# Cross-attention's parts turned and split earlier through a second bank, and the queue's reads, contexts and stores put in another order

## The edit

For cross-attention alone, the turns, the splits and the writes stand four to seven steps earlier. The first half of an item's turn goes into bank MB, which the routing and the sums use as well, so waits are added at the readers and writers of that bank. The six reads of the stack stand in three pieces of two at lags -15, -12 and -11 (before: three at -11 and three at -10), with rows of maxima between the first and the second. The next context's load stands ten steps later, and the store of a routed sequence three steps later. Some steps of the routing move by one.

```diff
-        RAW_AT, HI_AT, REST_AT, MID_AT, LO_AT = (-22, -18), (-21, -17), (-20, -16), (-18, -15), (-17, -14)
+        RAW_AT, HI_AT, REST_AT, MID_AT, LO_AT = (
+            ((-22, -18), (-28, -23)), ((-21, -17), (-27, -22)), ((-20, -16), (-26, -21)), ((-18, -15), (-25, -19)),
+            ((-17, -14), (-23, -18)))
...
+        def raw_bank(i, u):
+            return MB if i >= B and u == 0 else XB
+
-        WRITE_AT, READ_AT = (-16, -14, -13), (-11, -10)
-        STATS, AGGR, ROOT, NORM = (-54, -42), (-51, -41), (-49, -39), (-45, -32)
+        WRITE_AT, READ_AT = ((-16, -14, -13), (-21, -18, -17)), (
+            ((-11, ((0, 0), (0, 1), (0, 2))), (-10, ((1, 0), (1, 1), (1, 2)))),
+            ((-15, ((0, 0), (0, 1))), (-12, ((1, 0), (1, 1))), (-11, ((0, 2), (1, 2)))))
+        STATS, AGGR, ROOT, NORM = (-54, -43), (-51, -41), (-49, -39), (-45, -32)
...
         R_STATS, R_AGGR, R_ROOT, R_NORM, R_TURN, R_COPY, R_LOGITS, R_MAX, R_EXP, R_GATES, R_CHOSEN, R_WEIGHTS, R_RANK, R_FITS, R_VALUES, R_INDEX = (
-            ADDED + d for d in (1, 2, 3, 9, 11, 12, 15, 16, 17, 20, 22, 24, 25, 26, 27, 28))
+            ADDED + d for d in (1, 3, 4, 9, 12, 13, 15, 16, 18, 20, 22, 24, 25, 26, 27, 28))
...
-                    if (i := at(n, VALUES + 2, B, ITEMS - 2)) is not None:
+                    if (i := at(n, VALUES + 12, B, ITEMS - 2)) is not None:
                         load_ctx(i - B + 2)
...
-                    if (i := at(n, R_WEIGHTS + 1, B, ITEMS)) is not None:
+                    if (i := at(n, R_WEIGHTS + 4, B, ITEMS)) is not None:
                         store(i - B)
...
                     reach(eng, rest_made, 2 * i + u)
-                    if u == 0:
+                    if i >= B and u == 0:
+                        eng.wait_ge(v_copied, B)
+                        eng.wait_ge(sum_used, 2 * (i - 4) + 1)
+                        if i - 6 >= B:
+                            RD.wait(eng, "slot", i - 6 - B)
+                    else:
                         reach(eng, sum_used, 2 * (i - 4) + 2)
                     for j in range(4):
-                        ins = pe.transpose(XB[:, j * P:(j + 1) * P], raw_block(i, u, j), ident[:])
+                        ins = pe.transpose(raw_bank(i, u)[:, j * P:(j + 1) * P], raw_block(i, u, j), ident[:])
...
+                        if i + 3 >= B:
+                            eng.wait_ge(rest_made, 2 * min(i + 3, ITEMS - 1) + 1)
...
+                        eng.wait_ge(rest_made, 2 * min(i + 5, ITEMS - 1) + 1)
```

More of the change, by code:

```diff
@@ L306, in ctx_count @@
             return 16 * (b // 2 + 1)
-        RAW_AT, HI_AT, REST_AT, MID_AT, LO_AT = (-22, -18), (-21, -17), (-20, -16), (-18, -15), (-17, -14)
+        RAW_AT, HI_AT, REST_AT, MID_AT, LO_AT = (
+            ((-22, -18), (-28, -23)), ((-21, -17), (-27, -22)), ((-20, -16), (-26, -21)), ((-18, -15), (-25, -19)),
+            ((-17, -14), (-23, -18)))
         def split_at(n, lags):
             for u in range(2):
-                i = at(n, lags[u], 0, ITEMS)
+                i = prepared(n, (lags[0][u], lags[1][u]))
                 if i is not None:
                     yield i, u
-        WRITE_AT, READ_AT = (-16, -14, -13), (-11, -10)
-        STATS, AGGR, ROOT, NORM = (-54, -42), (-51, -41), (-49, -39), (-45, -32)
+        def raw_bank(i, u):
[4 more added lines that the diff above has]
+        STATS, AGGR, ROOT, NORM = (-54, -43), (-51, -41), (-49, -39), (-45, -32)
         XN_TURN = -42
@@ L398, in write_part, with read_parts @@
                         .then_inc(stk_st[i % 2], 16)
-                def read_parts(i, side):
-                    if side == 0:
+                def read_parts(i, reads):
+                    if reads[0] == (0, 0):
                         eng.wait_ge(stk_st[i % 2], 48 * (i // 2 + 1))
                         reach(eng, rescored, H * (i - 2))
-                    dst = (qT, kT)[side][i % 3]
-                    for c, two in enumerate((READ_Q, READ_K)[side]):
+                    for side, c in reads:
+                        dst = (qT, kT)[side][i % 3]
+                        two = (READ_Q, READ_K)[side][c]
                         src = stk[i % 2][two].rearrange("x (d a) n -> d x (a n)", d=D)
@@ L409, in read_parts @@
                         eng.dma_start(dst[c:DATA:3, :, :], src).then_inc(stacked[i % 3], 16)
-                    if side == 1 and i >= B:
+                    if reads[-1] == (1, 2) and i >= B:
                         b = i - B
@@ L413, in read_parts @@
                             eng.wait_ge(bias_copied, 1)
-                        eng.dma_start(dst[BIAS:TOP, :, :], biasT[3 * b:3 * b + 3, :].unsqueeze(1).to_broadcast([3, H, N]))\
+                        eng.dma_start(kT[i % 3][BIAS:TOP, :, :], biasT[3 * b:3 * b + 3, :].unsqueeze(1).to_broadcast([3, H, N]))\
                             .then_inc(stacked[i % 3], 16)
@@ L443, in _ @@
                         put_rows(*got)
-                    for i, side in once(n, READ_AT, 0, ITEMS):
-                        read_parts(i, side)
-                    for i, p in once(n, WRITE_AT, 0, ITEMS):
+                    for stage in range(2):
+                        for lag, reads in READ_AT[stage]:
+                            if (i := at(n, lag, stage * B, (stage + 1) * B)) is not None:
+                                read_parts(i, reads)
+                    for i, p in (*once(n, WRITE_AT[0], 0, B), *once(n, WRITE_AT[1], B, ITEMS)):
                         write_part(i, p)
-                    if (i := at(n, VALUES + 2, B, ITEMS - 2)) is not None:
+                    if (i := at(n, VALUES + 12, B, ITEMS - 2)) is not None:
                         load_ctx(i - B + 2)
@@ L663, in split_hi @@
                         reach(eng, stk_st[(i - 1) % 2], 48 * ((i - 1) // 2 + 1))
-                    a.activation(part_of(i, u, 0), XB[:].rearrange("p (j n) -> p j n", n=P), ACT.Copy).then_inc(hi_made, 1)
+                    a.activation(part_of(i, u, 0), raw_bank(i, u)[:].rearrange("p (j n) -> p j n", n=P), ACT.Copy).then_inc(hi_made, 1)
                 def split_mid(i, u):
@@ L921, in _ @@
                         reach(eng, lo_made, 2 * (i - 1) + u + 1)
-                        v.tensor_tensor(rem_of(u), XB[:].rearrange("p (j n) -> p j n", n=P), part_of(i, u, 0), ALU.subtract)\
-                            .then_inc(rest_made, 1)
+                        v.tensor_tensor(rem_of(u), raw_bank(i, u)[:].rearrange("p (j n) -> p j n", n=P), part_of(i, u, 0),
+                                        ALU.subtract).then_inc(rest_made, 1)
                     for i, tap in once(n, LEP_TAPS, 0, B):
```

## The computation

```python
x = x + _L0_attn_ref(_layernorm(x), w_qkv, b_qkv, w_lepe, b_lepe)
x = x + _L0_xattn_ref(ctx_2048, _layernorm(x), b, itok)
x = x + _L0_ffn_ref(_layernorm(x), wg, shared_w1, shared_w2, expert_w1, expert_w2)

def _L0_xattn_ref(memory, query, b, seq_len):
    k_mem, v_mem = jnp.split(memory, 2, axis=2)
    Q = _split_heads(query, 16) * 16 ** (-0.5)
    Kh, Vh = _split_heads(k_mem, 16), _split_heads(v_mem, 16)
    logits = jnp.einsum('bhqd,bhkd->bhqk', Q, Kh) + b
    valid = (jnp.arange(S)[None, :] < seq_len[:, 0:1]).astype(jnp.float32)
    logits = logits + MASK_VALUE * (1.0 - valid)[:, None, None, :]
    weights = softmax(logits, axis=-1)
    return merge_heads(jnp.einsum('bhqk,bhkd->bhqd', weights, Vh))
```

## Baseline

| | before |
|---|---|
| time, median of 3 | 1681.12 us (1680.13 to 1684.79) |
| profiled execution, its own time | 1685.59 us |
| its span | 1683.9 us |
| granted clock of TensorE, mean | 0.961 |
| TensorE matmul busy | 1524.3 us, 91% |
| VectorE busy | 855.9 us, 51% |
| ScalarE busy | 726.8 us, 43% |
| GpSimd busy | 892.3 us, 53% |

### One profiled run, no edit

How to read it: one execution, slowest core, us unless ns; L and a number is a source line. 1 busy time by engine, 2 the same in 40 slices (tenths; PEclk the granted TensorE clock), 3 DMA queues, 4 the chain that set the end, 5 groups by cost and what they waited for, 6 DMA issues and landing times. The chain is left out here.

```text
span 1683.9 us, 33537 instructions
## 1 busy us (share of the span) xinstructions
PE 1524.3 (91%) x11794; PEld 1256.7 (75%) x11794; DVE 855.9 (51%) x1935; ACT 726.8 (43%) x1467; POOL 892.3 (53%) x1191
## 2 busy tenths in 40 slices
PE   4799999988967888849999879999999999999996
PEld 2466666655544555528888779999999999999996
DVE  4899999997968989845343211111111111111111
ACT  3488888787867777723233111111111111111111
POOL 4666666632356666667777424444444444444443
PEclk9999999998989989969999989999999999999999
DMA  6443334356566775421111057777777777777774
GB/s 204 120 119 116 113 115 117 107 151 213 168 144 150 182 174 145 120 95 32 37 50 38 26 171 246 252 255 258 250 257 258 253 255 252 249 254 254 252 245 136
DMA packets 107985, 287.66 MB, mean 171 GB/s; under 512 B 28356, under 2 KB 84868, under 8 KB 93412
## 3 DMA queue, kind: packets, MB, share of 16 engines
q1 hardware_dynamic: 81252, 262.51, 47.5%
q0 software_dynamic: 26624, 23.76, 8.4%
HBM read 234.90 MB, written 49.82 MB: 169 GB/s over the span
## 5 line engine op out<-in xcount | busy, mean ns | idle before, releaser
L1327 POOL DMA_INDIRECT out<-yse,idx x128 | 184.8, 1444 | 365.4 <-DVE yse L1430 327.4
L809 DVE TENSOR_REDUCE nm<-bank 128x2 f32<-128x512 f32 x512 | 345.9, 684 | 60.4 <-PE bank L475 57.4
L1439 DVE TENSOR_TENSOR gTe<-bank,sge 128x480 f32<-128x480 f32 x128 | 84.2, 658 | 573.3 <-ACT sge L1415 573.3
L657 ACT ACTIVATE ex<-bank 128x512 f32<-128x512 f32 x512 | 299.9, 594 | 104.6 <-PE bank L512 100.9
L475 PE MATMUL bank<-kT,qT 99*128 99x256 bf16 x1024 | 207.3, 286 | 56.9 <-DMA kT<-biasT 40.8
L1415 ACT ACTIVATE sge<-bank 128x480 f32<-128x480 f32 x128 | 73.0, 570 | 391.8 <-PE bank L1370 391.8
L1370 PE MATMUL bank<-xgT,ew 128*128 128x160 f32 x1536 | 223.1, 302 | 9.1 <-DMA ew<-in_ew 8.1
L1370 PEld LDWEIGHTS bank<-xgT,ew 128*128 128x128 f32 x1536 | 212.8, 192 | 13.6 <-issue 12.0
L1370 PE MATMUL bank<-xgT,arena 128*128 128x160 f32 x1536 | 219.4, 300 | 0.8 <-DMA arena<-in_ew 0.8
L512 PE MATMUL bank<-qT,kT 102*128 102x256 bf16 x1024 | 205.6, 284 | 7.1 <-DMA qT<-nmT 3.8
L1370 PEld LDWEIGHTS bank<-xgT,arena 128*128 128x128 f32 x1536 | 211.2, 190 | 1.1 <-issue 1.0
(11 more groups left out here) (164 smaller groups left out, 2201.7 us busy)
## 6 DMA issues: line engine op xcount, KB each, us to landing
ew<-in_ew SPq DMA_DIRECT2D x32, 2304.0 KB, 8.6
arena<-in_ew SPq DMA_DIRECT2D x32, 2304.0 KB, 8.4
stk<-stg SPq DMA_DIRECT2D x96, 256.0 KB
qT<-stk SPq DMA_DIRECT2D x96, 256.0 KB
kT<-stk SPq DMA_DIRECT2D x96, 256.0 KB
cx<-in_ctx SPq DMA_DIRECT2D x16, 512.0 KB, 5.2
rows<-row SPq DMA_DIRECT2D x16, 320.0 KB
xt_dram<-xnT SPq DMA_DIRECT2D x16, 256.0 KB, 3.6
```

The lines of the kernel that those rows point to most:

```text
L657: a.activation(ex[:, h % (2 * G), :], bank[2 + h % 2][:], ACT.Exp, scale=float(D) ** -0.5)\
L809: v.tensor_reduce(nm[:, :, h], bank[h % 2][:].rearrange("p (t n) -> p t n", t=T), AX, ALU.max, negate=True).then_inc(max_found, 1)
L1327: pl.indirect_dma_start(out=y, out_offset=bass.IndirectOffsetOnAxis(ap=idx[k][:, c:c + 1].bitcast(U32), axis=0), in_=yse[par][:, c, :], in ...
L1439: v.tensor_tensor(gTe[par][:, half * HALF:(half + 1) * HALF], bank[2 * half][:, 0:HALF], sge[half][:], ALU.mult).then_inc(e_gated, 1)
```

## Forecast, written ahead of the run

TensorE waits for data in cross-attention (40.8 us for kT's last rows), then VectorE bounds it at 95% busy: 248 to 223 us. Gains outside the stretch and new waits cancel: 25 us less, 1656 us, range 1638 to 1676 us.

## On the chip

The kernel now needs 1.3% less time.

The changed kernel took 1663.13 us in the median (1662.39 to 1663.85), the kernel before 1682.95 us beside it: a ratio of 0.9869, 95% interval 0.9845 to 0.9893, so 19.8 us less. The profiled executions have spans of 1683.9 and 1660.8 us.

A forecast was written before the change was run, and what follows sets the result against it.

The forecast's parts named there:

- The lead removes the wait for kT: Cross-attention: chain from last write to scores gets 17 steps (20 us), not 13 (15 us); nearly all 40.8 us of waits go.
- the slow clock: TensorE in cross-attention: granted clock 0.90 against 1.00 in self-attention; some of the slow clock after each wait was to go.
- What contexts and stores are moved for: DMA queue in cross-attention: contexts and stores put behind the chain, named with the lead against kT's 40.8 us of waits.
- The rows of maxima as the way to the other side: Rows queue behind the first read, which awaits the writes: 3 us in each of 16 items, 48 us, about 1688 us; slower 0.07.
- VectorE comes next: Cross-attention: VectorE, busy 211.5 of 248 us (85%), limits the gain; at 95% the stretch takes 223 us, 25 us less.
- The sum: Whole kernel: 25 us less, 1656 us; a few microseconds gained outside the stretch are taken back by new waits.
- VectorE's share: VectorE's busy share of the cross-attention stretch: from 85% to 95%, as in self-attention, so 223 us in place of 248 us.
- The two new orders in TensorE's and ScalarE's work: New waits: TensorE's other-bank turn one step after routing's last reader; ScalarE's first part two steps less after the earlier item's write.

The follow-up runs named there:

- moved parts alone: The changed kernel with the load of contexts and the store of routed sequences back at their old queue places: 1670.35 us, ratio 0.9991 to the kernel before.

## Afterwards

### Why the prediction came near, and where it was wrong

**The main cause.** The time fell because TensorE no longer waits in cross-attention for the last rows of kT, the keys that an item's first scores need: 40.8 us of waits before, 2.7 us after, while those for the rows of maxima, which the second scores need, rose only from 3.8 to 11.8 us. It takes two parts of the diff together. With turns, splits, writes and reads moved forward alone the waits for kT were 0.6 us and the time that of the kernel before (ratio 0.9991), since the rows of maxima then wait 28.6 us in the same queue. With contexts and stores moved alone the kernel was 1.1% slower, or 0.6% with the store behind all reads. Both together gave 0.9869.

**The lead removes the wait for kT: right.** The forecast was that four more steps between the last write and the scores let nearly all of the 40.8 us go, with some of the slow clock. 38.1 us went, and the same matmuls of cross-attention took 8.6 us less at a granted clock of 0.95 in place of 0.91.

**What contexts and stores are moved for: missed.** This is the step that failed. The forecast named them beside the lead as one more help to the wait for kT. For that wait the lead is enough: with contexts and stores left at their old places it was 0.6 us. Their move is for the rows of maxima, with which the forecast did not connect it. The early first read now stands ahead of the rows of an item's second 8 heads. The store stood ahead of these rows in the kernel before as well, and all waits for rows were 3.8 us; with the early read ahead of them too they were 28.6 us, all for these rows. In the changed kernel the store put back alone, three steps, cost 7 us in cross-attention. With lead and old order, but the store issued from ScalarE's queue at its old step, the rows' waits fell from 28.6 to 13.3 us and cross-attention took 307.2 us, against 305.7 us of the changed kernel. So it is mainly the store's place in the queue, not its bytes. The context's move by itself was not tested, and that last run, which has the context early, does about as well without it. The Trainium skill, "DMA: Bandwidth & Descriptors", section "Queues, rings and completion order", says that each DMA engine takes a queue's descriptors in order and takes turns between queues; these runs agree, with 28.6 us of waits for the rows with the store in the common queue and 13.3 us with it in the other.

**The rows of maxima as the way to the other side: small, and for the most part elsewhere.** They were feared to cost 48 us behind the first read. TensorE waits 11.8 us for them, most of it in two waits of 5.6 and 4.2 us in items 22 and 23. Only 4.5 us are for the rows behind the first read. The other 7.3 us, with the longest wait, are for the rows of an item's first 8 heads, which the new order puts behind store and context. With the six reads back at their old lags the rows' waits fell to 4.4 us, but those for kT rose to 16.2 us and the items took 6 us more, on another chip, with a ratio of 0.9935: reading ahead of the rows is the better trade as far as these runs go.

**VectorE comes next: right, with a cost that was not seen.** TensorE's waits for it grew from 11.4 to 25.7 us, and in items 27 to 29 it is busy for 96%. But part of its time is new: the mask of chosen experts takes 1.18 us in place of 0.22 us in 8 items, while GpSimd makes the low part at its new place, and 11.3 us over all items in place of 6.8 us. The Trainium skill, "SBUF — State Buffer", section "Who interferes with whom", says that a VectorE copy or scalar operation in a two-port mode and a GpSimd operation take a shared pair of ports in turn, the later one blocked for the whole of the earlier; the trace agrees, the mask ending 0.08 us after GpSimd's operation each time. What the stage loses by it is open: with the mask one step later it took 0.58 us there and cross-attention was 4.2 us shorter, but not in the items that VectorE paces, and the ratio of the whole kernel (0.9890) shows no gain.

**The sum: 25 us forecast, 19.8 us measured.** The term that was too large is VectorE's share: the forecast set it to 95% over most of cross-attention. Over the 16 items it rose from 85% to 90% (275.1 of 306.2 us). Items 24 to 31 reached 96% (141.5 of 146.7 us); most of what is missing lies in items 21 to 23, which took 72.6 us before and 72.4 us after, with VectorE at 79%. The 15.7 us of waits for kT's bias between their first and last scores (6.64, 3.54 and 5.50 us) gave way there to one of 2.7 us for the bias, the two long ones for rows of maxima and 4 us for VectorE, so that TensorE's idle time went only from 18.2 to 17.6 us. Every variant took 67 to 78 us for these three items. Why the transfers are slow there was not found. That the total came near is in part luck: without the new order the lead gained nothing by the ratio (0.9991), and the forecast had counted that order towards another wait.

The two new orders in TensorE's and ScalarE's work that were feared cost little: TensorE's turns into the other bank show no wait in cross-attention, and the wait of ScalarE for the earlier item's write shows once, 3.7 us (2.5 us before).

### What to carry to other kernels

When a chain is moved forward in a shared queue, look at what its large transfers now stand ahead of: here the small transfers behind them became the next wait. Move the bulk that nobody waits for behind these, or into another queue, in the same change, and look which small transfers it then stands ahead of: here 7.3 us of waits moved to the rows of the other half. Judge the parts of such a change together, since here neither gained alone. Lay VectorE's operations beside GpSimd's in the timeline before choosing steps: here one of 0.22 us became one of 1.18 us.

### What the runs showed that was not expected

- Three transfers of 4 KB took 8.9 us from the end of their issue to the start of the work that waits for them, with two reads of 256 KB and a store of 576 KB ahead of them in the queue (moved parts alone).
- A VectorE operation of 0.22 us took 1.18 us when it began 0.28 us after a GpSimd tensor operation of 1.39 us, and 0.58 us when it began 0.88 us after one. Beside a scattered store that GpSimd issued it took 0.22 us when it began 0.3 us after one of 1.2 us (kernel before), and 0.41 us, ending 0.04 us after the store's issue, when it began 0.67 us after one of 1.03 us (moved parts alone).
- The slow stretch of items 21 to 23 came back within 0.1 us in a second profile of the same kernel, taken with other runs (72.4 us both times); in the first of them, from 470 to 480 us, the DMA engines were busy 93% of the time for 79 GB/s, against 64% for 183 GB/s at 580 to 600 us, and packets of 8 KB, which are the stack's reads, took 1.54 us each in place of 0.46 us.
